# Three small loads moved from SyncE's list to ScalarE's, and the keys' second half ahead of the tables

## The chip, the cores and the metric

The kernel runs on the 8 cores of one Trainium2 chip. Every core runs the same program on its own copy of the weights and its own share of the tokens. The time of an execution is that of its slowest core, in device microseconds; the number that is compared is the median over several executions.

## The reference

The program is a self-attention block, a cross-attention block and an MLP (layer 0), followed by a second cross-attention with an MLP (layer 1). The part that this change touches is the very start: the layer norm of x, the keys and the queries that come from it, and their rotary embedding.

```python
h = _ln(x, ln1_g, ln1_b)
q = (h @ sa_wq + sa_bq).reshape(Bx, Lx, H, HD) * scale
k = (h @ sa_wk + sa_bk).reshape(Bx, Lx, H, HD)
v = (h @ sa_wv + sa_bv).reshape(Bx, Lx, H, HD)
q = _apply_rope(q, cos[:Lx], sin[:Lx])
k = _apply_rope(k, cos[:Lx], sin[:Lx])
a = _attn(q, k, v, causal=True).reshape(Bx, Lx, E)
x = x + (a @ sa_wo + sa_bo)
...  # cross-attention and MLP of layer 0, then layer 1 (cross-attention, layer norm, MLP)
```

x is 2 x 1024 x 256 in float32; four cores share one of the two sequences.

## The kernel before, in words

Each core normalizes and projects all 1024 tokens of its sequence into keys and values (tile `xkey`, 8 blocks of 128 tokens), and takes 256 of them as its own queries, in two tiles of 128. The keys are handled in two halves of 512 tokens, called `("k", 0)` and `("k", 1)`.

The order of all work is one list, `ORDER`, merged from several threads of steps by the hand-written string `PLAN`. Every engine walks the same list and issues what is its part of a step, so each engine's order is fixed, and engines meet only at semaphores. Steps of PE called `fill` are matmuls of zeros (line 538) that keep TensorE busy while it would wait.

The steps at the start are these:

- `("stats", "ln1", 0)`: VectorE (DVE) takes the statistics of the keys' first half (line 948), GpSimd (POOL) the inverse root (line 1161), DVE normalizes the four blocks (line 967). It waits for both loads of the first half, `s_xkey[0]`.
- `("warm", 18)`: 18 matmuls on TensorE (line 573) that begin when the identity matrix `idf` has landed; DVE reads one number of their result (line 854).
- `("tr", "ln1", g)`: TensorE transposes two blocks (line 582), ScalarE (ACT) writes them to `hkey` with the norm's scale and shift from the columns `col` (line 1076).
- `("stats", "ln1", 1)`: the same statistics for the keys' second half, on DVE, waiting for `s_xkey[1]`; here ACT normalizes (line 1045).
- `("proj", ("k", 0), f)`: TensorE multiplies with `w_sa_wk` (line 605), DVE applies the rotary tables `cosT` and `sinT` (lines 869, 871, 876).

In DVE's own order the statistics of the second half stand between the normalization of the first half and the first projection of the keys. The bias rows `brow` (tile `hid` in the trace) are split by POOL into three bfloat16 parts (lines 1140, 1143), and SyncE (SP) then moves these parts into place (line 489).

All loads are in SP's list, which is issued in order from the start (lines 473 to 485). The ring of the loads is one queue, q1.

Of the kernel before, what the change touches and what calls it, by code (L numbers as in the profile page):

```python
# [74 lines left out]
def pieces(unit):  # L75

    return KT if unit[0] == "k" else 1
# [178 lines left out]
def build(nc, xk, xq, ctxT, sq, fcw, cols, rows, lnrow, ident, maskw, masks, trig, ones, out):  # L256
# [26 lines left out]
    with ExitStack() as ctx:  # L283
        def sb(name, shape, dt=F32):
            return ctx.enter_context(nc.sbuf_tensor(name, shape, dt))

        def sem(name):
            return ctx.enter_context(nc.semaphore(name))
# [6 lines left out]
        col = sb("col", [P, NCOLS])  # L295
        g4b4 = sb("g4b4", [P, 2, E])
        idf = sb("idf", [P, P])
# [28 lines left out]
        xkey = sb("xkey", [P, NKB, E])  # L326
# [5 lines left out]
        brow = hid[0:len(BIAS_ROWS), 2, 0:E]  # L332
# [19 lines left out]
        s_xkey = [sem(f"xkey_in{c}") for c in range(NCH)]  # L352
        s_x, s_ident, s_cols = sem("x_in"), sem("ident_in"), sem("cols_in")
        s_trig = [sem(f"trig_in{c}") for c in range(2)]
        s_rows, s_masks, s_ctx, s_lnrow = sem("rows_in"), sem("masks_in"), sem("ctx_in"), sem("lnrow_in")
# [40 lines left out]
        def after_ready(eng, s):  # L396

            eng.wait_ge(s_ready[RING_OF[s[0]]], use[s] + 1)
# [12 lines left out]
        def part_of(unit, i):  # L411

            if unit[0] == "k":
                return part[:, i, :].rearrange("p (f n) -> p f n", f=KT)
            return parts[:, small.index(unit) % NSMALL, i, 0:KT * width_of(unit)].rearrange("p (f n) -> p f n", f=KT)
# [31 lines left out]
        @block.sync  # L447
        def _(sp):
            def tiles(a):
                return a.rearrange("(t p) e -> p t e", p=P)  # L450

            def load(what):

                if what == "context":
                    sp.dma_start(cT[:, :, 0:LY], ctxT).then_inc(s_ctx, 16)
                elif what == "x":
                    sp.dma_start(x[:, :, :], tiles(xq)).then_inc(s_x, 16)
                elif what == "lnrow":
                    sp.dma_start(g4b4[:, :, :], lnrow).then_inc(s_lnrow, 16)
                elif what in w_sq:  # L460
                    sp.dma_start(w_sq[what][:, :, :], sq[what]).then_inc(s_w[what], 16)
                elif what[0] in ("up0", "up1"):
                    l = int(what[0] == "up1")
                    if l:

                        after_ready(sp, ("ctxv", 1))
                    sp.dma_start(w_up[l][:, what[1], :], fcw[2 * l][:, what[1], :]).then_inc(s_up[l], 16)
                else:
                    l, half = int(what[0] == "down1"), slice(what[1] * NM // 2, (what[1] + 1) * NM // 2)
                    sp.dma_start(w_down[l][:, half, :], fcw[1 + 2 * l][:, half, :]).then_inc(s_down[l], 16)  # L470

            half = CH // P // 2
            sp.dma_start(xkey[:, 0:half, :], tiles(xk)[:, 0:half, :]).then_inc(s_xkey[0], 16)
            sp.dma_start(idf[:, :], ident).then_inc(s_ident, 16)
            sp.dma_start(xkey[:, half:2 * half, :], tiles(xk)[:, half:2 * half, :]).then_inc(s_xkey[0], 16)
            sp.dma_start(col[:, :], cols).then_inc(s_cols, 16)
            sp.dma_start(w_sq["sa_wk"][:, :, :], sq["sa_wk"]).then_inc(s_w["sa_wk"], 16)
            sp.dma_start(brow[:, :], rows).then_inc(s_rows, 16)
            for table, rows_in in ((cosT, trig[0]), (sinT, trig[1])):
                sp.dma_start(table[:, 0:CH], rows_in[:, 0:CH]).then_inc(s_trig[0], 16)  # L480
            sp.dma_start(w_sq["sa_wq"][:, :, :], sq["sa_wq"]).then_inc(s_w["sa_wq"], 16)
            sp.dma_start(xkey[:, 2 * half:, :], tiles(xk)[:, 2 * half:, :]).then_inc(s_xkey[1], 16)
            sp.dma_start(mask_wide[:, :], maskw).then_inc(s_masks, 16)
            sp.dma_start(mask_f[:, :], masks).then_inc(s_masks, 16)
            sp.dma_start(w_sq["sa_wv"][:, :, :], sq["sa_wv"]).then_inc(s_w["sa_wv"], 16)

            sp.wait_ge(s_bpart, 3)
            for i in range(3):
                sp.dma_start(bias3[i:i + 1, :, :], bpart[:, i, :]).then_inc(s_bmove, 16)
            for table, rows_in in ((cosT, trig[0]), (sinT, trig[1])):  # L490
                sp.dma_start(table[:, CH:], rows_in[:, CH:]).then_inc(s_trig[1], 16)
            sp.dma_start(KA[SROW:SROW + 2].rearrange("r h c f n -> r (h c f n)").bitcast(F32), ones).then_inc(s_kones, 16)
            sp.dma_start(KC[SROW:SROW + 2].rearrange("r l h f n -> r (l h f n)").bitcast(F32),
                         ones[:, 0:HH * KT * LYP]).then_inc(s_kones, 16)

            for s in ORDER:
                k = s[0]
                if k == "load":
                    load(s[1])
                elif k == "place":  # L500

                    unit = s[1]
                    keys = unit[0] in ("k", "ctxk")
                    dst = KC[:, unit[1]] if unit[0] == "ctxk" else KA[:, :, unit[1]] if keys else Q[unit]
                    for i in range(3):
                        sp.wait_ge(s_part[unit][i], pieces(unit))
                        for g in range(NPROD)[(KPART if keys else QPART)[i]]:
                            sp.dma_start(dst[g:SROW:NPROD].rearrange("d h f n -> d h (f n)"),  # L508
                                         part_of(unit, i).rearrange("p f n -> p (f n)")).then_inc(s_put[unit], 16)
                elif k == "store":  # L510
                    t = s[1]
                    sp.wait_ge(s_o[t], O_READ["res", 1])
                    sp.dma_start(tiles(out)[:, t, :], x[:, t, :]).then_inc(s_stored, 16)
            sp.wait_ge(s_stored, 16 * NT)

        @block.tensor
        def _(pe):
# [43 lines left out]
            for s in ORDER:  # L561
# [13 lines left out]
                elif k == "tr":  # L575

                    _, what, g = s
                    if what == "ln1":
                        pe.wait_ge(s_xn, xn_before[what, g // 2] + g % 2 + 1)
# [18 lines left out]
                    ready(s, mm)  # L598
                elif k == "proj" and s[1][0] == "k":
                    _, (_, c), f = s  # L600
                    once(s_w["sa_wk"], 16)
                    for g in (2 * c, 2 * c + 1):
# [4 lines left out]
                    ready(s, mm)  # L607
                elif k == "proj":
                    _, unit, _ = s
                    name, n = unit  # L610
                    w = width_of(unit)
# [417 lines left out]

        @block.scalar  # L1030
        def _(act):
            for s in ORDER:
                k = s[0]
                if k == "table":
# [237 lines left out]
```

## Time and profile before

| what | us |
|---|---|
| median of 3 runs | 195.82 (195.32 to 197.04) |
| the profiled execution | 196.45 |
| its span on the slowest core, core 5 | 194.7 |
| outside the span | 1.75 |
| spans of the 8 cores | 191.8 to 194.7 |
| TensorE busy on core 5 | 179.7 (92% of the span) |
| VectorE busy on core 5 | 116.1 (60%) |

Times in the rows count from the start of the core's span. The span is from the first to the last instruction of a core. A row of the time line gives the start, the duration, the engine, the line, the operation with its tiles, and in brackets how long the engine was idle before it and what ended that. "SPq" is the time that SP needs to issue a DMA, which is not the time of the transfer.

### The profile page before, as it was taken

How to read it: one execution, taken by the hardware profiler on the slowest of the kernel's cores; microseconds unless marked ns; L12 is line 12 of the kernel's file. 1: busy time of each engine (PE TensorE's matmuls, PEld its weight loads, DVE VectorE, ACT ScalarE, POOL GpSimd, SP SyncE). 2: the span in 40 equal slices, each digit the busy share in tenths (PEclk: the TensorE clock that was granted, in tenths of full speed). 3: DMA queues.
4: the chain of work that ended last, by engine and by line, in shares of the span. 5: the costliest groups of instructions: out<-in, count | busy, mean ns of one | idle time of the engine just before them, and what ended most of it. 6: DMA issues, size and time to landing. Idle time of an engine off the chain costs nothing.

```text
span 194.7 us, 4562 instructions; the slowest of 8 cores (191.8 to 194.7 us)
## 1 busy us (share of the span) xinstructions
PE 179.7 (92%) x1749; PEld 112.2 (58%) x1749; DVE 116.1 (60%) x328; ACT 84.1 (43%) x161; POOL 30.1 (15%) x45
## 2 busy tenths in 40 slices
PE   2979999999999999999999699799999999989994
PEld 0354774665555666566677457447457676645473
DVE  2487999799999799952537355116043737554030
ACT  3044241335676554677562116820331457844110
POOL 1242295624230100000010001002000000034000
PEclk9999999999999999999999957999999999999999
DMA  5965289593927500373000370002316145000000
GB/s 117 249 221 166 84 210 197 149 239 78 253 78 172 91 2 3 83 146 75 3 0 18 74 206 2 3 0 63 98 47 138 34 82 193 0 3 0 0 27 27
DMA packets 14725, 17.67 MB, mean 91 GB/s; under 512 B 1692, under 2 KB 9964, under 8 KB 14700
## 3 DMA queue, kind: packets, MB, share of 16 engines
q1 hardware_dynamic: 14704, 17.38, 36.0%
q8 instruction: 14, 0.23, 0.5%
q14 instruction: 7, 0.06, 0.1%
HBM read 10.60 MB, written 0.26 MB: 56 GB/s over the span
## 4 chain that ended last, share of the span: by engine, by line
PE 62%; DVE 12%; DMA 7%; SPq 6%; issue 6%; ACT 4%; POOL 2%; DVEq 0%; POOLq 0%; ACTq 0%
PE ps_exp L797 8%; PE ps_o L828 8%; PE ps_o L771 7%; PE ps_exp L736 6%; PE ps_work L684 6%; DMA xkey<-in_xk 4%; PE ps_work L698 4%; SPq L508 4%; PE ps_o L538 4%; PE ps_work L686 3%; PE ps_work L655 3%; PE ps_work L634 3%; PE ps_work L645 2%; PE ps_work L814 2%; DVE hid L871 2%
## 5 line engine op out<-in xcount | busy, mean ns | idle before, releaser
L1103 ACT ACTIVATE probs<-ps_exp 128x512 f32<-128x512 f32 (+1 forms) x60 | 33.5, 570 | 16.4 <-PE ps_exp L736 7.9
L1161 POOL TENSOR_TENSOR inverse_root<-variance_and_eps,minus_half 128x1 f32<-128x1 f32 (+1 forms) x8 | 5.4, 671 | 110.5 <-DVE variance_and_eps L956 110.5
L981 DVE CUSTOM_DVE_ANT_0 ps_work<-ps_work,mask_wide 128x512 f32<-128x512 f32 x32 | 21.6, 710 | 0.7
L987 DVE TENSOR_REDUCE mcol<-ps_work 128x3 f32<-128x462 f32 (+1 forms) x24 | 13.8, 583 | 13.1 <-PE ps_work L686 11.4
L538 PE MATMUL ps_o<-ones,zeros 128*128 128x256 bf16 x140 | 21.1, 279 | 0.0
L684 PE MATMUL ps_work<-KA,Q_sa 96*128 96x512 bf16 x48 | 17.2, 385 | 0.3 <-DVE mcol L981 0.2
L797 PE MATMUL ps_exp<-w_up,hT_ln 128*128 128x512 f32 x32 | 15.9, 618 | 0.0
L771 PE MATMUL ps_o<-probs,V 128*17 128x128 f32 (+3 forms) x384 | 15.5, 251 | 0.0
L538 PEld LDWEIGHTS ps_o<-ones,zeros 128*128 128x128 bf16 x140 | 13.3, 100 | 3.7 <-issue 1.0
L736 PE MATMUL ps_exp<-Q_sa,KA 98*128 98x128 bf16 (+3 forms) x192 | 15.1, 206 | 0.0
L828 PE MATMUL ps_o<-w_down,hid 128*128 128x256 f32 x64 | 15.0, 386 | 0.0
L736 PEld LDWEIGHTS ps_exp<-Q_sa,KA 98*128 98x128 bf16 x192 | 11.1, 97 | 5.7 <-issue 3.4
L1117 ACT ACTIVATE hid<-ps_exp 128x512 f32<-128x512 f32 x8 | 4.8, 598 | 19.4 <-PE ps_exp L797 19.4
L828 PEld LDWEIGHTS ps_o<-w_down,hid 128*128 128x128 f32 x64 | 11.8, 190 | 1.9
L1109 ACT ACTIVATE Q_sa<-ps_work 2x512 bf16<-2x512 f32 x16 | 9.3, 589 | 7.4 <-PE ps_work L698 7.1
L1024 DVE COPY hid<-ps_work 128x512 f32<-128x512 f32 x8 | 5.5, 691 | 11.3 <-PE ps_work L814 11.3
L983 DVE TENSOR_REDUCE mlow<-ps_work 128x1 f32<-128x512 f32 x16 | 10.5, 684 | 0.7 <-PE ps_work L684 0.5
L698 PE MATMUL ps_work<-idb,mneg 128*2 128x128 bf16 x96 | 9.6, 225 | 1.3 <-DVE mneg L1001 1.1
L573 PE MATMUL ps_work<-ones 128*128 128x512 bf16 x18 | 7.0, 575 | 3.7 <-DMA idf<-in_ident 3.7
L771 PEld LDWEIGHTS ps_o<-probs,V 128*17 128x17 f32 x384 | 6.3, 96 | 6.7 <-issue 3.7
L698 PEld LDWEIGHTS ps_work<-idb,mneg 128*2 128x2 bf16 x96 | 5.4, 84 | 5.8 <-issue 5.0
L797 PEld LDWEIGHTS ps_exp<-w_up,hT_ln 128*128 128x128 f32 x32 | 5.4, 189 | 5.7 <-issue 5.7
(140 smaller groups left out, 302.0 us busy)
## 6 DMA issues: line engine op xcount, KB each, us to landing
KA<-part SPq DMA_DIRECT2D x12, 256.0 KB, 4.6
Q_sa<-parts SPq DMA_DIRECT2D x24, 64.0 KB, 2.2
w_up<-in_fc SPq DMA_DIRECT2D x2, 512.0 KB, 6.7
w_down<-in_fc SPq DMA_DIRECT2D x2, 512.0 KB, 7.2
w_down<-in_l1w SPq DMA_DIRECT2D x2, 512.0 KB, 5.3
w_up<-in_l1w SPq DMA_DIRECT2D x2, 512.0 KB, 6.1
KC<-parts SPq DMA_DIRECT2D x12, 80.0 KB, 2.6
Q_ca<-parts SPq DMA_DIRECT2D x12, 64.0 KB, 2.0
```

What stands on the lines that cost most here:

```text
L538: pe.matmul(dst[:, 0:CH // 2], zeros[:, :], ones3[:, 0:P].unsqueeze(1).to_broadcast([P, 2, P]), start=False, stop=True, skip_group_check=True)
L684: mm = pe.matmul(dst[:, :], q, head_of(KA[:, :, half], hh)[0:SROW, :], start=True, stop=True)
L698: mm = pe.matmul(dst[SROW:SROW + 2, h * P:(h + 1) * P], mneg[:, neg_nth[s[1:]], h, :], idb[:, :], start=(h == 0), stop=True, skip_group_ch ...
L736: mm = pe.matmul(dst[:, at + h * w:at + (h + 1) * w], kk, head_of(Q[att, t], hh)[:, P - w:P], start=(at + h == 0), stop=True, skip_group_c ...
L771: mm = pe.matmul(ps_o[t][p0:p0 + HD + 1, (hg + 1) * P - w:(hg + 1) * P], v, probs[:, slot, at + h * w:at + (h + 1) * w], start=(u == 0 and ...
L797: mm = pe.matmul(dst[:, :], hT["ln"][:, t, c, :], w_up[l][:, c, j * CH:(j + 1) * CH], start=False, stop=(c == KT - 1), skip_group_check=True)
L828: mm = pe.matmul(ps_o[i][:, 0:E], hid_of(t, j)[:, (c * n + q) * P:(c * n + q + 1) * P], w_down[l][:, m, :], start=False, stop=(m == NM - 1 ...
L981: ins = dve.tensor_tensor_reduce(src[:, :], src[:, :], mask_wide[:, :], 1.0, NEG, ALU.add, ALU.max, dst)
L983: ins = dve.tensor_reduce(dst, src[:, :], AX.X, ALU.max)
L987: dve.tensor_reduce(mcol[:, t, n % 2, heads[0]:heads[-1] + 1], view, AX.X, ALU.max).then_inc(free(s), 1)
L1103: act.activation(probs[:, n % NPROB, 0:w], bank(s)[:, 0:w], ACT.Exp, scale=SCALE).then_inc(free(s), 1)
L1109: act.activation(dst, bank(s)[SROW:SROW + 2, :].rearrange("p (h n) -> p h n", h=HG), ACT.Copy).then_inc(free(s), 1)
```

## The change

The loads of the identity, of the bias rows and of the norm's columns leave SP's list. ACT issues them, ahead of its first table load, in the order identity, rows, columns. In SP's list the keys' second half moves from the tenth place to the fourth, behind the keys' weights and ahead of the rotary tables and the queries' weights. The rest of SP's list keeps its order. PE, DVE and POOL execute the same instructions in the same order as before.

```diff
             sp.dma_start(xkey[:, 0:half, :], tiles(xk)[:, 0:half, :]).then_inc(s_xkey[0], 16)
-            sp.dma_start(idf[:, :], ident).then_inc(s_ident, 16)
             sp.dma_start(xkey[:, half:2 * half, :], tiles(xk)[:, half:2 * half, :]).then_inc(s_xkey[0], 16)
-            sp.dma_start(col[:, :], cols).then_inc(s_cols, 16)
             sp.dma_start(w_sq["sa_wk"][:, :, :], sq["sa_wk"]).then_inc(s_w["sa_wk"], 16)
-            sp.dma_start(brow[:, :], rows).then_inc(s_rows, 16)
+            sp.dma_start(xkey[:, 2 * half:, :], tiles(xk)[:, 2 * half:, :]).then_inc(s_xkey[1], 16)
             for table, rows_in in ((cosT, trig[0]), (sinT, trig[1])):
                 sp.dma_start(table[:, 0:CH], rows_in[:, 0:CH]).then_inc(s_trig[0], 16)
             sp.dma_start(w_sq["sa_wq"][:, :, :], sq["sa_wq"]).then_inc(s_w["sa_wq"], 16)
-            sp.dma_start(xkey[:, 2 * half:, :], tiles(xk)[:, 2 * half:, :]).then_inc(s_xkey[1], 16)
             sp.dma_start(mask_wide[:, :], maskw).then_inc(s_masks, 16)
...
         @block.scalar
         def _(act):
+            act.dma_start(idf[:, :], ident).then_inc(s_ident, 16)
+            act.dma_start(brow[:, :], rows).then_inc(s_rows, 16)
+            act.dma_start(col[:, :], cols).then_inc(s_cols, 16)
             for s in ORDER:
```

SP's list before, from the program's start (a row is a line of code, the tile that is written, the input, and partitions x elements):

```order
L473 DMA xkey<-in_xk 128x2x256
L474 DMA idf<-in_ident 128x128
L475 DMA xkey<-in_xk 128x2x256
L476 DMA col<-in_cols 128x18
L477 DMA w_sa_wk<-in_sa_wk 128x512
L478 DMA hid<-in_rows 20x256
L480 DMA cosT<-in_trig 128x512
L480 DMA sinT<-in_trig 128x512
L481 DMA w_sa_wq<-in_sa_wq 128x512
L482 DMA xkey<-in_xk 128x4x256
```

SP's list now, at the same place:

```order
L473 DMA xkey<-in_xk 128x2x256
L474 DMA xkey<-in_xk 128x2x256
L475 DMA w_sa_wk<-in_sa_wk 128x512
L476 DMA xkey<-in_xk 128x4x256
L478 DMA cosT<-in_trig 128x512
L478 DMA sinT<-in_trig 128x512
L479 DMA w_sa_wq<-in_sa_wq 128x512
```

The second load of the keys' first half is now second instead of third, and the keys' second half (128x4x256) fourth instead of tenth, ahead of both tables and of `w_sa_wq`.

ACT's list now, from the program's start; before, it began with the table load:

```order
L1029 DMA idf<-in_ident 128x128
L1030 DMA hid<-in_rows 20x256
L1031 DMA col<-in_cols 128x18
L1038 ACT_TABLE_LOAD
L1038 ACTIVATE scratch<-minus_half 1x1
L1076 ACTIVATE hkey<-ps_work,col 128x256 x4
```

Three DMAs stand ahead of ACT's first table load; its first work for the computation, line 1076, is as before.

## Rows read from the trace of the kernel before

**Rows 1.** The chain that ended last, core 5, its start: start us, us, what.

```profile
5.08 8.06 DMA xkey<-in_xk
```

**Rows 2.** Time line of VectorE on core 5, from 5 to 18 us.

```profile
6.26 1.41 DVE L948 BATCH_NORM_STATS2 st<-xkey 128x6 f32<-128x256 f32 x4 [3.66 <-DMA xkey<-in_xk]
...
10.20 2.29 DVE L967 TENSOR_SCALAR xkey<-xkey,mv,nw 128x256 f32<-128x256 f32 x4
...
13.16 1.41 DVE L948 BATCH_NORM_STATS2 st<-xkey 128x6 f32<-128x256 f32 x4 [0.61 <-DMA xkey<-in_xk]
...
17.14 0.75 DVE L869 SCALAR_TENSOR_TENSOR rot<-ps_work,col,cosT 128x512 f32<-128x512 f32 x1
```

**Rows 3.** Time lines of VectorE and TensorE on core 0, core 4 (5.25) and core 6.

```profile
6.32 1.40 DVE L948 BATCH_NORM_STATS2 st<-xkey 128x6 f32<-128x256 f32 x4 [3.71 <-DMA xkey<-in_xk]
12.69 1.41 DVE L948 BATCH_NORM_STATS2 st<-xkey 128x6 f32<-128x256 f32 x4
36.18 0.38 PE L684 MATMUL ps_work<-KA,Q_sa 96*128 96x512 bf16 x1
...
5.25 1.41 DVE L948 BATCH_NORM_STATS2 st<-xkey 128x6 f32<-128x256 f32 x4 [2.65 <-DMA xkey<-in_xk]
...
13.87 1.41 DVE L948 BATCH_NORM_STATS2 st<-xkey 128x6 f32<-128x256 f32 x4 [1.90 <-DMA xkey<-in_xk]
37.35 0.38 PE L684 MATMUL ps_work<-KA,Q_sa 96*128 96x512 bf16 x1
```

**Rows 4.** Spans and mean granted TensorE clock of two of the cores.

```profile
core 5: 194.7 us, clock 0.982
core 6: 192.6 us, clock 1.000
```

**Rows 5.** Core 5 in stretches of 3 us: engines' busy time, granted clock, DMA.

```profile
108.00:111.00 3.00, 1.27 (x12) 0.96 (x12) 0.68 (x2) 0.00 (x0) 0.00 (x0) 1.00 0.27 70
...
114.00:117.00 3.00, 3.00 (x17) 1.54 (x16) 1.40 (x4) 0.59 (x1) 0.00 (x0) 0.50 0.63 202
```

**Rows 6.** SyncE's issues on core 5: start us, us of issue.

```profile
0.74 0.45 SPq L473 DMA_DIRECT2D xkey<-in_xk  x1
1.25 0.45 SPq L474 DMA_DIRECT2D idf<-in_ident  x1
1.74 0.43 SPq L475 DMA_DIRECT2D xkey<-in_xk  x1
...
2.72 0.43 SPq L477 DMA_DIRECT2D w_sa_wk<-in_sa_wk  x1
```

**Rows 7.** DMA issues on core 5 up to 40 us: KB each, median us to landing.

```profile
w_sa_wk<-in_sa_wk SPq DMA_DIRECT2D x1, 256.0 KB, 4.7
```

**Rows 8.** Loads of tile xkey on core 5.

```profile
DMA to landing us min/median/max: 2.7/4.5/8.1
```

**Rows 9.** Core 5 in stretches of 1 us: busy times, granted clock, DMA share, GB/s.

```profile
2.00:3.00 1.00, 0.00 (x0) 0.00 (x0) 0.54 (x2) 0.22 (x2) 0.00 (x0) 1.00 0.90 281
...
4.00:5.00 1.00, 1.00 (x4) 0.33 (x3) 0.00 (x0) 0.00 (x0) 0.00 (x0) 1.00 0.85 107
```

**Rows 10.** Time line of TensorE on core 5, from 3 to 20 us.

```profile
3.72 6.99 PE L573 MATMUL ps_work<-ones 128*128 128x512 bf16 x18 [3.72 <-DMA idf<-in_ident]
11.35 0.66 PE L582 MATMUL ps_work<-idf,xkey 128*128 128x128 f32 x4 [0.64 <-DVE xkey L967]
...
14.40 3.67 PE L605 MATMUL ps_work<-hkey,w_sa_wk 128*128 128x512 f32 x8
```

**Rows 11.** Time line of ScalarE and GpSimd on core 5, up to 14 us.

```profile
0.73 1.28 ACT L1038 ACT_TABLE_LOAD   x1 [0.73 <-PEq L1261]
...
9.55 0.39 POOL L1140 CAST hid<-hid 20x256 bf16<-20x256 f32 x1
...
12.04 1.02 ACT L1076 ACTIVATE hkey<-ps_work,col 128x256 f32<-128x256 f32 x2 [9.81 <-PE ps_work L582]
```

## The prediction

> **What bounds the kernel now.** I read first the chain that ended last. It begins with SP's issues and then with one transfer, the keys' second half, which is issued at 5.08 us and holds the chain for 8.06 us, until 13.14 [rows 1]; DVE's statistics of that half follow at 13.16 [rows 2]. So the start hangs on a load. The time line of DVE shows how: DVE has two waits for loads there. It stands idle until 6.26 us for the keys' first half, normalizes it until 12.49 us, and then waits another 0.61 us, until 13.16 us, for the second half. Only after that come the statistics of the second half, and at 17.14 us the first rotary operation on the keys, which waits for neither load nor TensorE [rows 2].
>
> Does a microsecond at this place reach the end? The other cores answer this, since their loads land at different times. On core 0 the second statistics begin at 12.69 us and the first score matmul at 36.18; on core 6 at 13.87 and 37.35. That is 23.49 and 23.48 us [rows 3], and I found 23.47 to 23.49 on seven cores. From 13 to 37 us everything follows the start of the second statistics (I call it S2), whenever it is. For the rest I take the cores whose clock stays at full speed. Core 6 spans 192.6 us [rows 4], so it takes 178.7 us from S2 to the end; on the four such cores (1, 3, 6 and 7) it is 178.6 to 178.9. A microsecond on S2 is a microsecond at the end.
>
> The slowest core is not the one with the latest S2. Core 5 has a mean granted clock of 0.982 [rows 4]: TensorE stands idle for more than half of the stretch from 108 to 111 us, and then the granted clock falls to 0.50, the 1.2 GHz level, for about 6 us [rows 5]. Core 5 takes 194.7 - 13.16 = 181.5 us from S2 to the end, 2.8 more than core 6. The change does not touch this place; the fall adds the same on either side, and comes to different cores, so it only widens the range.
>
> **The change, part by part.** *The keys' second half earlier.* SP's issues take 0.43 to 0.46 us each, about 0.5 from one to the next [rows 6]. The load is now fourth, so it is issued at about 2.2 us instead of 5.08. It stands behind the keys' weights, which landed at 2.72 + 4.7 = 7.4 us [rows 6, 7] and land no later now, with less ahead of them. Its 512 KB take 1.9 us more at the 281 GB/s of the stretch from 2 to 3 us [rows 9]: it lands at about 9.3 us. DVE is ready for it after its own work on the first half. Core 0 shows how long this takes when nothing is waited for: from 6.32 to 12.69, so 6.37 us [rows 3]. On core 5 that gives 6.26 + 6.37 = 12.63 us, three microseconds behind the landing. The wait goes entirely, and S2 gains 13.16 - 12.63 = **0.53 us**, and is from then on bound by the first half's landing, S1.
>
> *The first half earlier.* Its second load was issued at 1.74 us, behind the identity, and landed 4.5 us later, at 6.24 [rows 6, 8]. Now it is issued in the identity's place, at 1.25. Bounds: it may gain nothing, if the transfer and not the issue set its landing. At most, it lands as soon as 256 KB at 281 GB/s, 0.93 us, have followed the first load, which landed at 0.74 + 2.7 = 3.44 [rows 6, 8, 9]: 4.4 us, a gain of 1.9. I take the 0.49 us of issue plus the 0.23 us that the identity's 64 KB take at 281 GB/s, since they no longer stand ahead of it in its own queue: **0.72 us**, S1 at 5.54. The value is nearer to the lower end because the rate in the stretch from 4 to 5 us is 107 GB/s at a busy share of 0.85 [rows 9], so something slow is in the engines there, and it need not go. I think it is the columns, 72 bytes in each of 128 partitions, which stand next behind it in SP's list.
>
> The Trainium skill speaks against this part: its page "DMA: Bandwidth & Descriptors", section "Issuing engines are not separate DMA queues", says that DMAs issued by different engines run on the same 16 DMA engines and interleave, and that only issue time is saved. By that rule the identity still takes its share of the engines, and this part would be worth 0.49 us and not 0.72; the trace of before has one queue of loads and can't show it.
>
> *What loses by it.* The two tables and `w_sa_wq` now come behind the 512 KB. The same bytes as before have moved when the last of them lands, so none lands after about 13.1 us, where the second half landed before [rows 1]. The tables are needed at about 17.1 - 1.25 = 15.9 us [rows 2], `w_sa_wq` not before the keys' eight products are through, at 14.40 + 3.67 - 1.25 = 16.8 us [rows 10]. No cost; without that cover each microsecond of lateness of the tables would be one on DVE. The masks and `w_sa_wv` keep the same bytes ahead of them. SP's next wait is for the bias parts, and these follow POOL's inverse root of the first half (the first cast at 9.55 [rows 11]), so the wait and all that is queued behind it on SP move forward with S1.
>
> *ACT.* Its three issues, some 1.4 us by the price on SP, go ahead of a table load of 1.28 us; its first real work is at 12.04 us [rows 11]. That is ready before 4 us: no cost. The columns and rows are needed at 12.04 and 9.55 and go out earlier than before.
>
> *TensorE.* The 18 warm-up matmuls wait for the identity: it is now issued at about 0.73 us, and with the 3.72 - 1.25 = 2.47 us from its issue to the first matmul of before [rows 6, 10], they begin at about 3.2 us and end by 10.2 (6.99 us [rows 10]). The transposes then begin at 11.35 - 0.72 = 10.6 us. The keys' first product is ready half of 3.67 us after 14.40, so 4.9 us after the first transpose [rows 10]: at 15.5 us, ahead of DVE's first rotary operation at 15.9. TensorE is next in line, with 0.4 us to spare.
>
> **The sum.** 0.53 + 0.72 = 1.25 us on S2 and on the end. Against the profiled execution: 196.45 - 1.25 = 195.2 us. That execution was 0.63 us above the median of the runs, so against the median 195.82 - 1.25 = **194.6 us**.
>
> **The rivals.** *Only the second half gains.* If S1 stays at 6.26, 0.53 us are left: 195.3 us. For it speak the low rate around 4.5 us and that the bytes needed in all are the same; against it that core 4 of the same execution began its statistics at 5.25 us [rows 3], so 6.26 is no floor.
>
> *TensorE becomes the bound.* If S1 falls towards 4.4 us, DVE would be ready for the first rotary operation at 4.4 + 6.37 + 3.98 = 14.75 us (3.98 from S2 to it [rows 2]); but the transposes can't begin before the warm-up ends at 10.2, so the product is ready at 15.1. The gain ends at 17.14 - 15.1 = 2.0 us: 193.8 us.
>
> *Slower: ACT's small loads go ahead of the first half.* If the DMA engines serve ACT's queue in turn with SP's, the identity's 512-byte and the columns' 72-byte packets come in between the packets of the first half, where before the columns stood behind them. The point from which the time grows is S1 = 13.16 - 6.37 = 6.79 us, 0.5 later than now. With a landing as late as that of the keys' weights before, 7.4 us [rows 6, 7], S2 would be at 13.8 and the time 0.6 longer: 196.4 us. For it speaks the slow stretch [rows 9]; against it that only 93 KB are concerned. The Trainium skill, on the same page under "Queues, rings and completion order", says that each DMA engine does take turns between its queues, packet by packet; no run here shows two queues of loads.
>
> *The change doesn't do what it says.* ACT's queue could start late, so that the identity comes late. It decides when the warm-up ends after 12.2 us, so when the identity lands behind 5.2, against 3.7 now. Then it would cost about what it is late; I price it at 0.5 us, 196.3 us.
>
> **How the numbers follow.** Both halves gain: 0.58, 194.6 us. Only the second: 0.25, 195.3. TensorE as the bound: 0.09, 193.8. Slower by ACT's small loads: 0.06, 196.4. Identity late: 0.02, 196.3. The runs before lie from 0.5 below to 1.2 above their median, from the clock's fall as I read it, and a median of runs moves less. The range reaches from 193.8 less 0.5 to 195.3 plus 0.7: 193.3 to 196.0. About 1%, here 1.96 us, is what a measurement of this kernel can tell from no change. The likeliest cases lie within it. Faster by more than 1% needs the TensorE case, or the upper end of the first with luck in the clock: 0.17. Slower by more than 1% needs two mishaps: 0.03. Within: 0.80.
>
> **What would show it.** In the trace after: DVE's second statistics without a wait for a load, 6.4 us behind the first; S1 between 5 and 6 us; the first score matmul 23.5 us behind S2; the warm-up from about 3.2 us; the tables landed before 13.1 us. I am wrong if DVE waits for TensorE at line 869, if S1 is not below 6 us, or if the span shrinks by something else than S2 does, other than by the clock.

## Result and profile after

The kernel after takes 193.8 us (median of 21 runs, 192.8 at the lowest). The ratio to the kernel before is 0.9888 [0.9864, 0.9911]; it, and the shares, spans and medians of kernels further down, are over the runs that are left when disturbed ones are taken out. Of 195.82 us that is 2.2 us less (1.7 to 2.7), where 1.25 were forecast. The time lies in the range, on the fast side of the 194.6, and the change is just past the 1% from which I speak of faster; the interval reaches across that 1%.

The spans of the profiled execution (193.81 us), against [rows 4]:

```profile
core 0: 189.3 us, clock 1.000
...
core 7: 192.0 us, clock 0.991
```

The chain that ended last, on core 7: start us, us, what. It answers to [rows 1]:

```profile
1.25 4.29 DMA xkey<-in_xk
5.56 1.42 DVE st L945 x4
```

The chain now begins with the second load of the keys' first half; the second half is gone from it. VectorE's time line on the same core answers to [rows 2, 3] (line 948 is now 945, 869 is 866):

```profile
5.56 1.41 DVE L945 BATCH_NORM_STATS2 st<-xkey 128x6 f32<-128x256 f32 x4 [2.96 <-DMA xkey<-in_xk]
...
9.50 2.29 DVE L964 TENSOR_SCALAR xkey<-xkey,mv,nw 128x256 f32<-128x256 f32 x4
11.71 0.14 DVE L851 COPY scratch<-ps_work 1x1 f32<-1x1 f32 x1
11.78 1.38 DVE L945 BATCH_NORM_STATS2 st<-xkey 128x6 f32<-128x256 f32 x4
...
15.81 0.75 DVE L866 SCALAR_TENSOR_TENSOR rot<-ps_work,col,cosT 128x512 f32<-128x512 f32 x1
```

S1 is 5.56 us here. S2 follows at 11.78 with no wait, 6.22 us behind, and the first rotary operation at 15.81. Over the 8 cores the mean of S1 fell from 6.21 to 5.49 and that of S2 from 13.21 to 11.70. TensorE in the same stretch, and then at its first score matmul:

```profile
4.58 5.90 PE L570 MATMUL ps_work<-ones 128*128 128x512 bf16 x18 [4.58 <-DMA idf<-in_ident]
10.65 0.66 PE L579 MATMUL ps_work<-idf,xkey 128*128 128x128 f32 x4 [0.17 <-DVE xkey L964]
...
13.70 3.67 PE L602 MATMUL ps_work<-hkey,w_sa_wk 128*128 128x512 f32 x8
...
35.32 0.38 PE L681 MATMUL ps_work<-KA,Q_sa 96*128 96x512 bf16 x1
```

The score matmul is 23.54 us behind S2, against 23.48 and 23.49 in [rows 3]. The warm-up begins at 4.58 here. Over the cores it begins at 3.5 to 4.6 us, where it began at 3.6 to 4.6 before: no earlier, although the identity is issued half a microsecond sooner. ScalarE's start, against [rows 11]:

```profile
0.74 0.42 ACTq L1029 DMA_DIRECT2D idf<-in_ident  x1
1.19 0.67 ACTq L1030 DMA_DIRECT2D hid<-in_rows  x1
1.89 0.35 ACTq L1031 DMA_DIRECT2D col<-in_cols  x1
2.28 1.28 ACT L1038 ACT_TABLE_LOAD   x1 [2.28 <-issue]
```

The issues take 1.44 us together, and ScalarE has nothing to do until the transposes come at 11.34.

Up to 90 us behind S2 the two kernels run nearly alike: in the median of every 10 us, VectorE's operations stand within 0.3 us of where they stood, and on four of the eight cores within 0.1 us. Then the kernel after gains a second time. At about 108 us TensorE waits for the cross-attention queries of the second tile, `Q_ca<-parts`, moved by SyncE. This is the place of [rows 5]. SyncE's issues on core 1 before:

```profile
104.89 3.06 SPq L508 DMA_DIRECT2D Q_ca<-parts  x5
...
108.37 0.55 SPq L508 DMA_DIRECT2D Q_ca<-parts  x1
108.98 0.71 SPq L470 DMA_DIRECT2D w_down<-in_fc  x1
```

The same on core 1 after:

```profile
103.67 3.69 SPq L505 DMA_DIRECT2D Q_ca<-parts  x6
107.40 0.58 SPq L470 DMA_DIRECT2D w_down<-in_fc  x1
108.02 0.43 SPq L461 DMA_DIRECT2D w_l_wq<-in_l_wq  x1
108.90 0.56 SPq L505 DMA_DIRECT2D KC<-parts  x1
```

Before, the fifth issue ends at 104.89 + 3.06 = 107.95, and the sixth begins at 108.37: a gap of 0.42 us. After, the six run through, and a gap of 0.45 us stands between 108.02 + 0.43 and 108.90. The trace shows nothing that is waited for in it. I call it the pause. On all cores and in both kernels it lies between SyncE's 74th and 75th DMA, counted from the start; with three DMAs fewer ahead, the 75th is another one. Who waits for it is TensorE. Its first matmul with these queries, on core 1 before:

```profile
110.46 0.36 PE L686 MATMUL ps_work<-KC,Q_ca 96*128 96x154 bf16 x3 [1.54 <-DMA Q_ca<-parts]
```

The same matmul after:

```profile
108.90 0.36 PE L683 MATMUL ps_work<-KC,Q_ca 96*128 96x154 bf16 x3 [1.19 <-DMA Q_ca<-parts]
```

Over the 8 cores this wait fell from 1.72 to 1.35 us in the mean (1.53 to 2.08 before, 1.17 to 1.63 after). The granted clock still falls behind it on some cores; core 7 after, in stretches of 3 us with the columns of [rows 5]:

```profile
108.00:111.00 3.00, 1.69 (x14) 1.19 (x15) 1.28 (x3) 0.38 (x1) 0.00 (x0) 0.96 0.58 96
111.00:114.00 3.00, 3.00 (x13) 1.88 (x14) 1.51 (x7) 0.59 (x1) 0.00 (x0) 0.50 0.87 222
```

It falls on fewer cores. In 19 runs of after 38 of 152 core executions had a granted clock below 0.998, 25%. Of before, in the 27 runs taken beside the first experiments, 94 of 216 had, 44%.

### The profile page after: what moved, and what is told of

Read it like the earlier page. It is cut to its first block, busy times and chain, and to the rows that moved or that the text cites. A ratio compares the mean times of both kernels' runs of the same rounds, so it can differ in the third digit from the quotient of the medians.

```text
span 192.0 us, 4562 instructions; the slowest of 8 cores (189.3 to 192.0 us)
## 1 busy us (share of the span) xinstructions
PE 176.9 (92%) x1749; PEld 111.1 (58%) x1749; DVE 116.0 (60%) x328; ACT 84.0 (44%) x161; POOL 30.1 (16%) x45
## 4 chain that ended last, share of the span: by engine, by line
PE 68%; DVE 14%; issue 5%; ACT 5%; DMA 3%; SPq 2%; POOL 1%; DVEq 0%; POOLq 0%; ACTq 0%
PE ps_exp L794 8%; PE ps_o L825 8%; PE ps_o L768 7%; PE ps_work L681 6%; PE ps_exp L733 6%; PE ps_work L631 4%; PE ps_work L695 4%; PE ps_o L535 4%; PE ps_work L642 3%; PE ps_work L652 3%; PE ps_work L683 3%; DMA xkey<-in_xk 2%; PE ps_work L811 2%; DVE mcol L984 2%; PE ps_work L602 2%
## 5 line engine op out<-in xcount | busy, mean ns | idle before, releaser
L535 PEld LDWEIGHTS ps_o<-ones,zeros 128*128 128x128 bf16 x140 | 13.2, 99 | 3.7 <-issue 1.0
L570 PE MATMUL ps_work<-ones 128*128 128x512 bf16 x18 | 5.9, 501 | 4.6 <-DMA idf<-in_ident 4.6
```

The lines of the kernel that those rows point to most:

```text
L535: pe.matmul(dst[:, 0:CH // 2], zeros[:, :], ones3[:, 0:P].unsqueeze(1).to_broadcast([P, 2, P]), start=False, stop=True, skip_group_check=True)
```

## Experiments

Theory A: the gain is the start, through S2, plus SyncE's pause, which left the moves that TensorE waits for; the smaller hole also spares some cores the fall of the clock. Rival B: the start alone, and the rest is chance of the clock. Rival C: the new order of the loads gives it all, and the move to ScalarE nothing.

In the table S1, S2 and the wait for `Q_ca` are means over the cores of the profiled execution. The two columns behind them are over the runs that count, as above: the mean span of cores at full clock (granted 0.998 or more), and the share of core executions whose clock fell.

| kernel | S1 | S2 | wait for Q_ca | span at full clock | clock fell | ratio to before |
|---|---|---|---|---|---|---|
| before | 6.21 | 13.21 | 1.72 | 191.75 | 44% of 216 | 1 |
| after | 5.49 | 11.70 | 1.35 | 190.09 | 25% of 152 | 0.9888 [0.9864, 0.9911] |
| e1, order only | 6.35 | 12.57 | 1.83 | 191.17 | 34% of 80 | 0.9945 [0.9913, 0.9977] |
| e2, ScalarE only | 5.66 | 12.89 | 1.43 | 191.22 | 26% of 96 | 0.9909 [0.9875, 0.9942] |
| e3, after and 3 DMAs | 5.88 | 12.10 | 1.80 | 190.57 | 45% of 96 | 0.9959 [0.9920, 0.9999] |
| e4, before and 6 DMAs | 6.24 | 13.23 | 1.29 | 191.49 | 31% of 88 | 0.9953 [0.9919, 0.9986] |
| e5, columns later | 5.52 | 11.73 | 1.30 | 190.07 | 3 of 24 | 0.9824 [0.9683, 0.9965] |
| e6, half on ScalarE (cores 0 to 3) | 5.44 | 14.20 | 1.31 | 192.73 | 3 of 56 | 0.9964 [0.9922, 1.0006] |
| e7, after and 10 fills | 5.44 | 11.65 | 0.23 | 190.16 | 0 of 48 | 0.9784 [0.9730, 0.9839] |
| e8, queries split | 5.59 | 11.80 | 2.98 | 190.33 | 62 of 72 | 1.0097 [1.0044, 1.0151] |
| e9, split, then wait | 5.90 | 12.11 | 0.00 | 189.62 | 0 of 40 | 0.9760 [0.9708, 0.9813] |
| e10, before and 10 fills | 6.32 | 13.08 | 0.64 | 191.98 | 8 of 96 | 0.9922 [0.9884, 0.9960] |

**e1, the order alone.** SyncE keeps all its loads; only the keys' second half moves.

```diff
             sp.dma_start(brow[:, :], rows).then_inc(s_rows, 16)
+            sp.dma_start(xkey[:, 2 * half:, :], tiles(xk)[:, 2 * half:, :]).then_inc(s_xkey[1], 16)
...
-            sp.dma_start(xkey[:, 2 * half:, :], tiles(xk)[:, 2 * half:, :]).then_inc(s_xkey[1], 16)
```

> SP keeps all its loads, and the keys' second half moves ahead of the tables (behind weights and bias rows); ScalarE issues nothing. Theory A (start and SP's stall): the first half's landing stays at a mean of 6.2 us over the cores, the second statistics come 6.2 us behind it without a wait, at 12.4 instead of 13.2; SP's stall of 0.42 us stays ahead of the last part of the first cross-attention queries, and TensorE's wait for them stays at 1.5 to 2.1 us. Gain 0.8 us, ratio 0.996. Theory B (the start alone, and the rest of the 2.2 us is the clock's chance): the same 0.8 us. Theory C (the second half was the only wait that mattered, all of the gain is the order): ratio 0.989 as with the whole change.

S1 stays (6.35), the wait for the second half is gone, and S2 comes 6.22 us behind S1, 0.64 sooner than before. The wait for `Q_ca` is that of before, 1.83, since SyncE still issues as many DMAs. The ratio, 0.9945, is half of the change's. So C falls.

**e2, ScalarE's part alone.** The identity, rows and columns go to ScalarE, and the second half keeps its place behind `w_sa_wq`.

```diff
-            sp.dma_start(idf[:, :], ident).then_inc(s_ident, 16)
...
+            act.dma_start(idf[:, :], ident).then_inc(s_ident, 16)
+            act.dma_start(brow[:, :], rows).then_inc(s_rows, 16)
+            act.dma_start(col[:, :], cols).then_inc(s_cols, 16)
```

> Identity, rows and columns on ScalarE, but the keys' second half stays in its place behind tables and query weights. Theory A: first half at 5.5 us on the mean, the second half lands about a microsecond earlier than 13.1 (issued 1.4 us earlier, the same bytes ahead), so the second statistics at about 12.2; and SP's stall falls behind the last part of the queries, so that TensorE's wait there shrinks by 0.4 us. Gain 1.0 + 0.4, with fewer falls of the clock more: ratio 0.991 to 0.993. Theory B: 1.0 us, ratio 0.995, TensorE's wait unchanged. Theory C: ratio 1.000.

S1 moves as with the whole change, to 5.66, but VectorE then waits for the second half; core 0:

```profile
5.67 1.40 DVE L945 BATCH_NORM_STATS2 st<-xkey 128x6 f32<-128x256 f32 x4 [3.07 <-DMA xkey<-in_xk]
13.07 1.41 DVE L945 BATCH_NORM_STATS2 st<-xkey 128x6 f32<-128x256 f32 x4 [1.11 <-DMA xkey<-in_xk]
```

I had expected S2 at 12.2; it is 12.89 in the mean, only 0.3 less than before, so at the start the two parts need each other. The kernel still gains 0.9%. What it has besides S2 is SyncE's list shorter by three: the wait for `Q_ca` is 1.43, and 26% of the core executions fall.

**e3, after with three DMAs more.** Three loads of 4 KB into an unused tile are issued by SyncE at about 17 to 22 us, where it has nothing else to do.

```diff
                     unit = s[1]
+                    if unit == ("k", 0):
+                        for i in range(3):
+                            sp.dma_start(pad[:, i, :], ident[0:16, 0:64]).then_inc(s_pad, 16)
```

> The changed kernel with three further loads of 4 KB on SP, into a tile that nobody reads, while SP waits for the keys' first parts (some 17 to 22 us). Start as changed: second statistics at a mean of 11.7 us. Theory A: SP has issued as many DMAs as before at each later place, so its stall of 0.42 us is back ahead of the last part of the first cross-attention queries, and TensorE's wait there is back at 1.5 to 2.1 us; cores whose clock does not fall take 178.5 to 178.9 us from the second statistics to the end, against 178.2 to 178.7 with the change; ratio 0.992 to 0.994. Theory B: all as with the change, ratio 0.989, wait 1.4 us.

The start is that of after (S2 is at 12.10 in the profiled execution, at the late end of what the kernels with this start show). The pause is back ahead of the sixth move, and so is the wait, 1.80; 45% of the core executions fall. Cores at full clock take 0.48 us longer than after, about what the wait grew by, 0.45. SyncE's six moves on core 1:

```profile
103.80 4.05 SPq L510 DMA_DIRECT2D Q_ca<-parts  x6
```

TensorE's first matmul with them:

```profile
109.36 0.36 PE L689 MATMUL ps_work<-KC,Q_ca 96*128 96x154 bf16 x3 [1.52 <-DMA Q_ca<-parts]
```

More than half of the gain is lost (0.9959 against 0.9888, the intervals apart) by three loads that nobody waits for. B falls.

**e4, before with six DMAs more.** The same lines with `range(6)` in the kernel before. The pause then comes six DMAs earlier in the old list, ahead of the whole row of moves.

> The kernel before with six such loads of 4 KB on SP, in the same place, and the start untouched. Theory A: SP's stall falls six DMAs earlier in the program, between two weight loads that nobody waits for, and TensorE's wait for the queries shrinks by 0.4 us, so the clock falls on fewer cores: gain 0.4 to 1.0 us, ratio 0.995 to 0.998. Theory B: ratio 1.000, wait unchanged, stall where it was.

SyncE's six moves on core 1 now run through, in 3.71 us instead of 4.04:

```profile
104.86 3.71 SPq L513 DMA_DIRECT2D Q_ca<-parts  x6
```

The start is untouched (S1 6.24, S2 13.23), and yet the wait is 1.29, 31% fall, and the ratio is 0.9953 [0.9919, 0.9986]. Adding six useless loads makes the kernel before faster. Cores at full clock gain 0.26 of the 0.43 us by which the wait shrank. A stands.

**e5, the columns later.** I had suspected the columns' 72-byte packets of slowing the first half [rows 9].

```diff
-            act.dma_start(col[:, :], cols).then_inc(s_cols, 16)
...
                     act.activation(scratch[0:1, s[2]:s[2] + 1], minus_half[0:1, :], s[1])
+                    if s[2] == 0:
+                        act.dma_start(col[:, :], cols).then_inc(s_cols, 16)
```

> The kernel after, with the columns issued by ScalarE behind its first activation instead of ahead of its table load, so that their 72-byte packets come some 2 us later. Theory: these packets are what slows the landing of the keys' first half. Then the first statistics (S1, mean over the cores 5.49 us after the change) move to about 5.0 us, the second ones follow 6.22 us behind, and the ratio to the kernel before is about 0.986. Rival: the first half lands as it does because of the bytes and other loads in the engines; then S1 stays at 5.4 to 5.6 and the ratio at 0.989, as after the change. In either case the wait for Q_ca at about 108 us stays at 1.3 to 1.4 us.

S1 is 5.52 against 5.49 and cores at full clock span 190.07 against 190.09. But the columns left only 0.07 us later than after (1.96 against 1.89 on core 1), since ScalarE issues past its table load. So this run moved the suspect hardly at all, and whether the columns slow the first half stays open; its ratio, from three runs, says nothing more than that of after.

**e6, the first half's second load on ScalarE.** It goes out first there, at 0.75 us, ahead of the identity.

```diff
-            sp.dma_start(xkey[:, half:2 * half, :], tiles(xk)[:, half:2 * half, :]).then_inc(s_xkey[0], 16)
...
+            act.dma_start(xkey[:, half:2 * half, :], tiles_k[:, half:2 * half, :]).then_inc(s_xkey[0], 16)
             act.dma_start(idf[:, :], ident).then_inc(s_ident, 16)
```

> The kernel after, with the second load of the keys' first half issued by ScalarE as its first, ahead of the identity, so it goes out at about 0.75 us instead of 1.25, and the identity half a microsecond later. If issue time sets S1, S1 falls from 5.49 to about 5.0 us and the ratio to the kernel before is 0.986. If the transfers set it, S1 stays at about 5.5 and the ratio at 0.989. Against both: the warm-up begins with the identity, so it moves half a microsecond later; if the transposes then wait for its end, the first product comes after VectorE is ready for it and up to 0.4 us are lost, ratio 0.991. SyncE has one DMA less, so its pause after 74 DMAs moves by one more and the wait for Q_ca stays at 1.3 to 1.4 us.

TensorE's warm-up and first transposes on core 3:

```profile
6.55 6.77 PE L569 MATMUL ps_work<-ones 128*128 128x512 bf16 x18 [6.55 <-DMA idf<-in_ident]
13.16 0.60 PE L578 MATMUL ps_work<-idf,xkey 128*128 128x128 f32 x4
```

VectorE on the same core:

```profile
4.30 1.41 DVE L944 BATCH_NORM_STATS2 st<-xkey 128x6 f32<-128x256 f32 x4 [1.70 <-DMA xkey<-in_xk]
13.37 0.15 DVE L850 COPY scratch<-ps_work 1x1 f32<-1x1 f32 x1 [3.33 <-PE ps_work L569]
13.44 1.39 DVE L944 BATCH_NORM_STATS2 st<-xkey 128x6 f32<-128x256 f32 x4
```

The first half landed sooner on this core (4.30 us; cores 1 and 3 gained, 0 and 2 did not), but the identity at 6.5 us. The warm-up ended at 13.2, and VectorE's reading of its result, line 850, stands ahead of the second statistics. S2 was at 13.0 to 15.6 us on cores 0 to 3. I had expected half a microsecond of lateness and 0.991; the identity was 2.5 to 4.6 us later than after on these cores, and the ratio is 0.9964. This is the prediction's case of a late identity, which it let count from 5.2 us; an identity at 3.5 to 4.6 us, as after, costs nothing. One thing here stays open: only 3 of 56 core executions fell, though the wait for `Q_ca` was 1.2 to 1.5 us.

**e7, the hole filled.** Ten more fill matmuls ahead of the matmul that waits for `Q_ca`.

```diff
-... b2 c1 a3 *7 a1 *6 n1 ...
+... b2 c1 a3 *7 a1 *16 n1 ...
```

> The kernel after, with 16 instead of 6 fill matmuls ahead of the first score matmul of the second tile's cross-attention, the place at about 108 us where TensorE waits for Q_ca. Ten more take 10 x 0.107 = 1.1 us and lie in a wait of 1.17 to 1.63 us, so they delay nothing. Theory: the idle hole there is what the clock falls after. Then cores that fall become few (25% of the core executions after the change, under 8% here), cores at full clock span 190.1 us as before it, the slowest core is some 1.3 us sooner, and the ratio to the kernel before is about 0.981. Rival: the falls have another cause (something in the minutes or cores, or the idle places behind it); then a quarter of the cores still falls and the ratio stays at 0.989.

Core 7 in the stretch of the hole:

```profile
107.40 1.91 PE L535 MATMUL ps_o<-ones,zeros 128*128 128x256 bf16 x16
109.56 0.36 PE L683 MATMUL ps_work<-KC,Q_ca 96*128 96x154 bf16 x3 [0.25 <-DMA Q_ca<-parts]
```

Cores at full clock are as fast as after (190.16), and none of 48 fell. The ratio is 0.9784, the median 192.6 us. The hole is what the falls follow from. The slowest core of eight was one that fell in 18 of 19 executions of after; here it never is. This version beats both kernels.

**e8, the six moves on two queues.** ScalarE issues three of the six.

```diff
-                    for i in range(3):
+                    for i in range(1 if unit == ("ca", 1) else 3):
                         sp.wait_ge(s_part[unit][i], pieces(unit))
...
+                elif s == ("place", ("ca", 1)):
+                    unit = s[1]
+                    for i in (1, 2):
+                        act.wait_ge(s_part[unit][i], pieces(unit))
+                        ...
+                            act.dma_start(Q[unit][g:SROW:NPROD]...).then_inc(s_put[unit], 16)
```

> The kernel after, with three of the six moves of the second tile's cross-attention queries (Q_ca<-parts at 104 to 108 us) issued by ScalarE while SyncE issues the other three. Theory: TensorE waits there because one queue issues six in a row, 3.7 to 4.0 us; with two queues the last is issued some 1.8 us sooner, the wait of 1.35 us goes, the hole and with it most falls of the clock too: cores at full clock span about 188.9 us instead of 190.1, median 191 to 191.5, ratio 0.974. Rival: a new wait comes in its place, since ScalarE issues ahead of its evacuation of the first tile's output (ps_o to osb), which TensorE's next transposes wait for: then half of the gain is lost, ratio 0.983.

Slower than before, 1.0097. The issues end earlier, but the wait grows, to 2.98 us in the mean and 3.50 on core 7. SyncE's issues on core 7:

```profile
103.32 1.80 SPq L505 DMA_DIRECT2D Q_ca<-parts  x3
105.18 0.56 SPq L470 DMA_DIRECT2D w_down<-in_fc  x1
```

ScalarE's issues, beside them:

```profile
104.11 1.91 ACTq L1053 DMA_DIRECT2D Q_ca<-parts  x3
```

The six moves' time from issue to landing:

```profile
DMA to landing us min/median/max: 1.9/2.0/6.0
```

And TensorE's first matmul behind them:

```profile
111.59 0.54 PE L683 MATMUL ps_work<-KC,Q_ca 96*128 96x154 bf16 x3 [3.50 <-DMA Q_ca<-parts]
```

After, no move on this core took longer than 2.2 us to land, and none on any core longer than 2.4. Here one took 6.0 (4.6 to 6.1 over the cores): SyncE, done with its three, starts the 512 KB of `w_down` at 105.18, while ScalarE still issues until 106.02. The late move is ScalarE's last, the only one of the six that is issued behind `w_down`. Both of my theories for this run missed; I formed the one that e9 tests. The Trainium skill, "DMA: Bandwidth & Descriptors", section "Queues, rings and completion order", says that a DMA engine takes turns between the queues it has work for, packet by packet. The 6.0 us are in line with it, though they do not show the turns: a late move on another queue has no precedence over a large load.

**e9, the split, and SyncE waits.** SyncE starts what follows only when all six have landed.

```diff
+                    if unit == ("ca", 1):
+                        sp.wait_ge(s_put[unit], 16 * NPROD)
```

> The kernel that split the six moves of Q_ca between SyncE and ScalarE, with one wait more: SyncE starts the loads and moves that follow (w_down, w_l_wq, KC) only when all six moves have landed. The split alone made TensorE's wait 3.5 us long instead of 1.4: one of ScalarE's three moves landed 6.0 us after its issue. Theory: SyncE's 512 KB load of w_down, issued at 105.2 us and so ahead of ScalarE's last moves, took the DMA engines from them. Then with the wait all six land about 2 us after their issue, TensorE's wait at 108 us is 0 to 0.6 us, cores at full clock span about 189 us and few cores fall; ratio to the kernel before 0.972 to 0.977. Rival: the moves on ScalarE's queue are slow by themselves; then TensorE's wait stays at 3 us or more, nearly every core falls and the ratio stays at about 1.01.

The same six moves on core 7, from issue to landing:

```profile
DMA to landing us min/median/max: 1.9/2.0/2.0
```

TensorE at the place of the hole, the fills and the matmul that waited:

```profile
108.13 0.82 PE L537 MATMUL ps_o<-ones,zeros 128*128 128x256 bf16 x6
108.79 0.37 PE L685 MATMUL ps_work<-KC,Q_ca 96*128 96x154 bf16 x3
```

All moves land in 2.0 us here, and in 2.5 at most on the other cores; TensorE waits on no core, none of 40 falls, and cores at full clock span 189.62, half a microsecond less than after. With 0.976 and a median of 192.1 us it is the fastest kernel of the study. The intervals of e9 and e7 overlap; only the spans at full clock tell them apart. The wait also holds back `w_l_wq` and the moves of `KC`, which e8 issued just behind the late move, so how the 4 us of lateness divide among these loads stays open.

**e10, the hole of before filled.** The edit of e7 in the kernel before.

> The kernel before, with 16 instead of 6 fill matmuls at the wait for Q_ca at about 108 us; the start and all DMAs are untouched. The wait is 1.5 to 2.1 us there, so 1.1 us of fills leave 0.4 to 1.0 us of it. If the falls of the clock (44% of the core executions of before) follow from that hole alone, they become few, the cores at full clock stay at 191.8 us, and the ratio to the kernel before is 0.986 to 0.989: as much as the whole change, with no change at the start. If the rest of the hole is still enough for falls, or they have another cause, a third or more of the cores fall and the ratio is 0.995 to 1.0.

8 of 96 fall instead of 44%, and the ratio is 0.9922 [0.9884, 0.9960]. I had said 0.986 to 0.989; about 0.64 us of wait remain, and in 6 of the 12 executions the slowest core is one of those 8. So filling the hole alone is worth about 1.5 us of before, and the change on top of it takes the ratio further, from 0.9922 to the 0.9784 of e7.

**e11, three waits more.** What does the pause go by? After, with three more waits of SyncE that end at once, and no DMA more.

```diff
+                    if unit == ("k", 0):
+                        for i in range(3):
+                            sp.wait_ge(s_bpart, 3)
```

> The kernel after, with three waits of SyncE more at about 22 us, on a semaphore that has long been reached: instructions, but no DMAs and no bytes moved. In every kernel in which it can be seen, SyncE pauses 0.42 us between its 74th and 75th DMA. If the pause goes by the number of DMAs, it stays there, ahead of KC<-parts, and TensorE's wait for Q_ca stays at 1.2 to 1.5 us. If it goes by the place in the stream of instructions, it comes up to three DMAs earlier, ahead of the last of the six Q_ca<-parts as in the kernel before; these six then take 4.0 instead of 3.7 us to issue and TensorE waits 1.6 to 2.0 us.

One run, 193.67 us. SyncE's issues on core 1:

```profile
103.91 3.69 SPq L508 DMA_DIRECT2D Q_ca<-parts  x6
108.04 0.34 SPq L470 DMA_DIRECT2D w_down<-in_fc  x1
```

The pause now stands between 103.91 + 3.69 = 107.60 and 108.04, between the 72nd and the 73rd DMA on all cores. The trace shows two more semaphore instructions on SyncE, and the pause is two DMAs earlier. So it goes by the place in SyncE's stream of instructions, not by the number of DMAs: in every kernel here in which it can be seen, it stands ahead of SyncE's 77th traced instruction. It is just behind the sixth move, so TensorE's wait stays at 1.2 to 1.4 us.

## Why the prediction was right, and where it was wrong

**The chain through S2 held.** S1 was forecast to gain 0.72 us and gained 0.72 in the mean of the cores. That it is so exact is luck: in the seven kernels with this start (after, e3, e5, e7, e8, e9 and e11) S1 is 5.42 to 5.90, mean 5.60, and in the three with that of before (before, e4 and e10) 6.21 to 6.32, mean 6.26, so 0.65. The Trainium skill's rule ("DMA: Bandwidth & Descriptors", section "Issuing engines are not separate DMA queues") gave 0.49; 0.65 lies between the rule and my sum, and the scatter of the executions does not decide between them.

**VectorE's own time was mis-sized by little.** From S1 to S2 without a wait it takes 6.22 us, not the 6.37 of core 0 [rows 3]. Core 0 of before did wait. VectorE's last operation there ahead of S2, and the landings of the three loads of `xkey`:

```profile
12.46 0.14 DVE L854 COPY scratch<-ps_work 1x1 f32<-1x1 f32 x1
DMA to landing us min/median/max: 3.2/4.5/7.7
```

From the start of this operation to S2 at 12.69 it is 0.23 us, where it is 0.07 after (11.71 to 11.78). The second half, issued at 5.01, landed 7.7 us later, at 12.7: the 0.15 us were a wait for it, so short that the view puts no bracket. With 6.22 the first part of the sum is 13.16 - 12.48 = 0.68 and not 0.53, and the forecast would have been 1.40 instead of 1.25. S2 gained 1.51 in the profiled executions and 1.36 over the same ten kernels (13.17 to 11.82). The e3 kernel, which has the new start and the old hole, confirms the term at the end: its cores at full clock span 190.57 against 191.75, 1.18 less.

**Landings.** The second half landed at 2.25 + 8.7 = 10.95 us on core 7, not at 9.3. The keys' weights were at 1.75 + 5.8 = 7.55, near the 7.4 forecast, but the 512 KB took 3.4 us more instead of 1.9; the 281 GB/s did not hold. The landing is still 0.8 us ahead of S2, not three, so the cover is thinner than I said. The tables were there at 9.9 and 12.6 us, as forecast; `w_sa_wq` at 13.3, 0.2 behind the forecast and long before its use at 18.55. The identity landed at 0.74 + 3.8 = 4.5 us there, and the warm-up began at 3.5 to 4.6 over the cores, not 3.2: the 2.47 us from issue to first matmul, read on core 5 of before, were 2.8 to 3.8 here. On some cores the transposes follow straight on the warm-up, on others 0.2 to 1 us after it; in e6, where the identity came 2.5 to 4.6 us later, cores at full clock took 2.6 us longer (192.73 against 190.09).

**The failed step is the sentence that the change does not touch the place at 108 us, and that the fall of the clock adds the same on either side.** I counted SyncE's list only as an order of loads at the start. Three DMAs fewer also moved a pause of 0.41 to 0.45 us, which stood in the list all along, out of the moves that TensorE waits for. That took 0.37 us from the wait. From S2 to the end, cores at full clock took 178.6 to 178.9 us before and take 178.2 to 178.7 now. And it took the share of falls from 44 to 25%. At both shares nearly every execution still has a core that fell: the slowest core was one in all 27 executions of before and in 18 of 19 of after. So it counts, too, how far a core falls. A core with a mean granted clock of 0.985 to 0.998 took 1.6 us longer than those at full clock (191.66 against 190.09 after), one below 0.985 took 2.8 us longer (192.90 after; 2.6 before, 194.32 against 191.75). The deeper falls came in 30 of 216 core executions before and in 4 of 152 after. With this gain one of the prediction's own signs of being wrong came true: the span shrank by something else than S2, and the 0.37 us are not the clock.

The sum as it came: 1.36 from S2 and 0.37 from the wait, 1.73, against 1.66 measured on cores at full clock (191.75 to 190.09). The mean of the slowest core, the time less the 1.75 us outside the span, went from 194.4 to 192.2; the half microsecond beyond the 1.66 I put to fewer and less deep falls. That e3 brings the falls back, and e7 removes them with nothing else changed, shows that they follow from this place, though e1 (34% at 1.83 us of wait) and e6 (3 of 56 at 1.31) show that the length of the wait alone does not say how many; the division is worked out from means and may be off by some tenths.

**The rivals.** That only the second half gains fell with S1. TensorE never became the bound: line 866 waits for nothing. A loss by ScalarE's small loads ahead of the first half did not come, S1 fell on the mean. The late identity did not come after, but came in e6, for another reason than ScalarE's queue starting late. Its point of 5.2 us was too late by the prediction's own figures: VectorE reads the warm-up's result (line 854) just ahead of S2, and with S2 at 11.9 and a warm-up of 6.99 us, lateness counts from an identity at about 4.8. For faster by over 1% I had asked for TensorE's case or luck in the clock; it was neither.

## What to carry to other kernels

When a change takes instructions out of a queue's list, follow every later place where that queue serves an engine that waits, and not only the place of the edit: the issues there may stand differently against a pause that depends on the position in the list. Where the slowest of many cores counts, look in a profile for idle holes of TensorE that some cores answer with a lower clock; filling one costs nothing if the fills fit in the wait (in e7 cores at full clock span 190.16 us, against 190.09). And before spreading moves over two queues, see which large load the first queue then starts sooner.

## What the runs showed of the hardware

SyncE pauses 0.41 to 0.45 us at one place of its instruction stream, on every core, whatever stands there; e11 moves it by two DMAs with two more instructions. (In e8 and e9 a wait of more than 15 us lies at that place and hides it.) The traces tie it to a load of instructions. The profile lists a DMA queue called "q14 instruction", with seven packets of 8 KB per core in the program's time. One of them follows the pause. In before, core 1, from 106 to 113 us (packets, MB, share of the 16 DMA engines):

```profile
q14 instruction: 1, 0.01, 0.4%
```

In e4, where the pause lies at 82 us, there is none in that stretch on core 1, and one from 82 to 89 us:

```profile
q14 instruction: 1, 0.01, 0.7%
```

So it is on all cores: in before this packet starts at 108.6 to 109.7 us, in e4 at 84.2 to 88.5, and the other six stay within 3 us of where they were. It starts 0.6 us or more after the pause has ended, so whether SyncE waits for instructions in the pause is not shown. While the loads pile up, an issue on SyncE takes much longer than 0.45 us; after, on core 7:

```profile
3.77 0.73 SPq L479 DMA_DIRECT2D w_sa_wq<-in_sa_wq  x1
4.55 1.98 SPq L480 DMA_DIRECT2D mask_wide<-in_maskw  x1
```

Here nobody waited for it. The identity, issued first of all on ScalarE's queue, landed 3.8 us after its issue (core 7; 2.8 to 3.8 over the cores), although it is only 64 KB. Behind 256 KB of keys on the same queue (e6, core 3) it was 5.3 us, from 1.26 to 6.55. That is not the 256 KB alone: in before it stood behind as much, with no second queue beside it, and took 2.47 us on core 5.
